# A decoder layer on one core: VectorE's mask and maximum ahead of the second rotary products, the swapped halves added behind the sums

## The chip, the core and the metric

The kernel runs on one core of a Trainium2 chip. The metric is the device time of one execution in microseconds (us). A core has five engines that run their own instruction streams and meet at semaphores: TensorE (matrix products; PE in the rows, PEld for its weight loads), VectorE (DVE), ScalarE (ACT), GpSimd (POOL) and SyncE (SP), which here only issues DMAs.

## The reference

A decoder layer on x of 32 x 64 x 256 in float32: self-attention along the axis of 32, then cross-attention with rotary positions to a context of 64 keys, then a quantised feed-forward layer. The part around the change is the cross-attention:

```python
q_nope = (q_c @ W_uq).reshape(b, lq, H, HD).transpose(0, 2, 1, 3)
q_rope = (q_c @ W_qr).reshape(b, lq, H, R).transpose(0, 2, 1, 3)
...
q_rope = _rope(q_rope, lq)      # concatenate([x1*cos - x2*sin, x1*sin + x2*cos])
k_rope = _rope(k_rope, lk)
scores = (einsum('bhqd,bkhd->bhqk', q_nope, k_nope) + einsum('bhqr,bkr->bhqk', q_rope, k_rope)) * scale
scores = jnp.where(good[:, None, :, :], scores, NEG)    # k_ids within LOOKBACK of seg_id
attn = jax.nn.softmax(scores, axis=-1)
out = jnp.einsum('bhqk,bkhd->bqhd', attn, v).reshape(b, lq, H * HD)
return out @ W_o
```

There are 16 heads, a rotary part of 64 numbers and a latent part of 64.

## The kernel before

The 2048 rows are 16 tiles of 128 rows. Stage A (steps of `step_a`) does the self-attention and writes its result to DRAM; stage B (steps of `step_b`) does the cross-attention and the feed-forward layer. In both, `sweep` runs a software pipeline of steps i = -2 to 19, and step i works on several tiles at once: on tile i+3 and i+2 (standardisation, compressed queries), on i+1 (queries), on i (scores and softmax), on i-1 (weighing of the values and projection) and on i-2 and i-3 (feed-forward). Every engine's order is written out by hand in its own `step_b`; there is no scheduler. What one engine needs of another it waits for on a semaphore that counts tiles, and buffers alternate between two halves with the parity p.

The pieces of step i of stage B that the change and the prediction speak of:

- TensorE, in this order: first rotary product of tile i+1 (L843, `wq_rope`, into bank 0), scores of tile i (L864, `scores_b`, which need `b_q_lat` and `b_q_rot`), second rotary product of i+1 (bank 1), turning of the softmax weights of i-1 (L873, `turn_p`), transpose of the next rows, first latent product of i+1 (L843, `wq_latent`; it overwrites bank 0 and so waits for `b_q_parts`), weighing of the values of i-1 (L889, `weigh_b`; it overwrites the banks of the scores and so waits for `b_masked` of tile i, and for `b_pt`, the turned weights), compressed queries of i+2, second latent product of i+1 (bank 1, waits for the second `b_q_parts`), projection of i-1 (L899) in two halves with a transpose of quantised rows between, and the feed-forward product.
- VectorE: residual of i-2 (L1118), `rope_queries` of i+1 for bank 0 (L1107 twice: times cosine into `qq`, times sine into `q_sin`), the feed-forward's last scaling, two standardisations (L1006), `rope_queries` for bank 1, `mask_b` of i (L1097), `row_max` (L1019), statistics (L998), quantisation of i-2 (L1122 to L1142), `add_rope` of i+1 (L1113: `qq` plus the swapped halves `q_sw`), `sums` of i (L1024) and `reciprocals` (L1029).
- SyncE: `swap_halves` of i+1 (L375) issues four DMAs of 128 KB that copy `q_sin` into `q_sw` with the halves exchanged, once both rotary pairs are done; then the store of a finished tile and the load of a new one.
- GpSimd: `submax` (L273, scores less maximum, after L1019), `normalise` (L281, exponentials times reciprocal, after L1029), and small operations of the standardisations.
- ScalarE: copies of the turned weights (L581), copies of the latent products (L597), the exponentials (L488) and others.

In the first steps there is less of this, and VectorE also rotates the keys of four groups of tiles (`rope_keys`, L1057 and L1060).

Of the kernel before, what the change touches and what calls it, by code (L numbers as in the profile page):

```python
# [43 lines left out]
def live(t):  # L44

    return 0 <= t < NT
# [21 lines left out]
def nth(t, p):  # L68

    return 8 * (t - p + 2)  # L70
# [9 lines left out]
def decoder_layer(nc, x, ctx_t, seg, w_qkv_t, w_out_t, w_kvc, w_kvc_t, w_dq, w_uq_t, w_qr,  # L80
                  w_uk_t, w_kr, w_uv_t, w_o, w_ff, b_ff, ident_c, causal_c, parity_c,
                  cos_c, sin_c, sin_q_c, kidx_c, x1_dram, out):
    with ExitStack() as ctx:  # L83
# [881 lines left out]
        def _(eng):  # L965
# [135 lines left out]
            def rope_queries(t, p, g):  # L1101
                eng.wait_ge(b_q_ps, 4 * t + g + 1)
                need(eng, b_s_ps, t - 1)
                need(eng, q_swapped, 64 * t)
                src = bank[g][:, :].rearrange("p (h q) -> p h q", q=N)
                for dst, table in ((qq[:, p, 1, 4 * g:4 * g + 4, :], cos_t), (q_sin[:, 4 * g:4 * g + 4, :], sin_q)):
                    last = eng.tensor_tensor(dst.rearrange("p h (b q) -> p (h b) q", b=BPT), src,  # L1107
                                             table[:, None, :].to_broadcast([P, HP, N]), ALU.mult)
                last.then_inc(b_q_parts, 1)

            def add_rope(t, p):
                eng.wait_ge(q_swapped, 64 * (t + 1))
                eng.tensor_tensor(qq[:, p, 1, :, :], qq[:, p, 1, :, :], q_sw[:, :, :], ALU.add).then_inc(b_q_rot, 1)  # L1113
# [37 lines left out]
            def step_b(i, p):  # L1151

                if i == -2:
                    statistics(0, p, xall[:, 0, :], x1_in[p], nth(0, p), stat, mv, b_stat, b_mean, b_xh)
                if live(i - 2):
                    residual_b(i - 2, p)
                    statistics(i - 2, p, x2[:, p, :], c_x2, i - 1, stat3, mv3, c_stat, c_mean, c_h)
                if live(i + 1):
                    rope_queries(i + 1, 1 - p, 0)
                if live(i - 3):  # L1160
                    finish(i - 3, 1 - p)
                if live(i + 2):
                    standardise(i + 2, p, xall[:, i + 2, :], mv, rstd, xh, b_rstd, b_xt_ps, i + 1, b_xh)
                if live(i - 2):
                    standardise(i - 2, p, x2[:, p, :], mv3, rstd3, h3, c_rstd, c_ssq, i - 3, c_h)
                if live(i + 1):
                    rope_queries(i + 1, 1 - p, 1)
                if live(i):
                    mask_b(i, p)
                    row_max(i, p, N, b_masked, b_max)  # L1170
                    if softmax_on_vector(i):
                        submax(eng, i, p, N, b_max, b_exp, b_diff)
                if live(i + 3):
                    statistics(i + 3, 1 - p, xall[:, i + 3, :], x1_in[1 - p], nth(i + 3, 1 - p), stat, mv, b_stat, b_mean, b_xh)
                if live(i - 2):
                    largest(i - 2, p)
                    quantise(i - 2, p)
                if i in (-2, -1):
                    rope_keys(i + 2)
                if i == -2:  # L1180
                    window_b()
                if live(i + 1):
                    add_rope(i + 1, 1 - p)
                if i in (-1, 0):
                    rope_keys(i + 3)
                if live(i):
                    sums(i, p, N, b_exp, b_sum)
                    reciprocals(i, p, b_sum, b_rec)
                    if softmax_on_vector(i):
                        normalise(eng, i, p, N, b_rec, b_pt_ps, 2, b_norm)  # L1190

            sweep(step_b)

# [52 lines left out]
```

## Time and profile before

| | us |
|---|---|
| median of 3 runs | 380.7 |
| lowest and highest | 380.15, 382.66 |
| the profiled execution's own time | 378.23 |
| its span, first to last instruction | 376.1 |
| TensorE matmuls busy | 329.7 (88%) |
| VectorE busy | 285.5 (76%) |
| GpSimd busy | 163.8 (44%) |
| ScalarE busy | 160.8 (43%) |

The mean granted clock of TensorE is 0.968 of full speed. Stage B begins at about 130 us and ends with the span. A timeline row gives the start from the span's beginning, the duration, the engine, the line, the operation and its tiles (output <- input), how many instructions are merged in the row, and in brackets the idle time of the engine just before it with what ended it.

### The profile page before, as it was taken

The page shows a single profiled execution, that of the slowest core. Times are in us where ns is not written, and L with a number is a line of the kernel's source. Part 1 is how long each engine was busy: PE and PEld are TensorE (multiplying, and loading weights), DVE is VectorE, ACT ScalarE, POOL GpSimd, SP SyncE. Part 2 cuts the span into 40 slices and gives each one's busy share as a digit, 9 for nine tenths or more (in the row PEclk, how much of TensorE's full clock was granted, in tenths as well). Part 3 has the DMA queues.
Part 4 walks back from the last instruction along what each step waited for, and adds up shares of the span by engine and source line. Part 5 has one row for each costly group of instructions (what it writes and reads, how often), then busy time and mean ns, then how long its engine had stood idle before and what let it go on. Part 6 is the DMA issues. An engine that isn't in the chain of part 4 may idle for free. (4 is left out here: it accounts for less than half of the span.)

```text
span 376.1 us, 14440 instructions
## 1 busy us (share of the span) xinstructions
PE 329.7 (88%) x6076; PEld 277.9 (74%) x6076; DVE 285.5 (76%) x585; ACT 160.8 (43%) x351; POOL 163.8 (44%) x214
## 2 busy tenths in 40 slices
PE   6949799998999999699999999999999999996661
PEld 5838677786877478688888897888889788875440
DVE  1557968786865377978889889889888988898713
ACT  1433444453534844145336335533633553364211
POOL 1433444444434210655455555655455565444202
PEclk9988999999999999899999999999999999999976
DMA  4592344111011242243033213303311330320000
GB/s 138 159 364 106 88 126 131 46 46 49 27 38 39 58 111 66 53 99 71 9 80 85 53 39 84 85 4 86 86 42 47 85 72 2 73 70 18 1 14 28
DMA packets 19199, 27.08 MB, mean 72 GB/s; under 512 B 5248, under 2 KB 15040, under 8 KB 19008
## 3 DMA queue, kind: packets, MB, share of 16 engines
q1 hardware_dynamic: 18572, 25.95, 25.2%
q8 instruction: 48, 0.79, 0.9%
q10 hardware_dynamic: 564, 0.21, 0.2%
q14 instruction: 15, 0.12, 0.1%
HBM read 12.53 MB, written 4.19 MB: 44 GB/s over the span
## 5 line engine op out<-in xcount | busy, mean ns | idle before, releaser
L273 POOL TENSOR_TENSOR sd<-sm,mx 128x512 f32<-128x512 f32 (+1 forms) x31 | 45.4, 1465 | 67.1 <-DVE mx L1019 67.1
L281 POOL TENSOR_TENSOR pn<-pe,ri 128x512 f32<-128x512 f32 (+1 forms) x31 | 45.4, 1464 | 54.2 <-DVE ri L1029 54.2
L899 PE MATMUL bank<-wvo,ctxo 128*128 128x256 f32 x256 | 63.4, 395 | 2.3 <-ACT ctxo L591 2.3
L899 PEld LDWEIGHTS bank<-wvo,ctxo 128*128 128x128 f32 x256 | 47.2, 194 | 9.8 <-ACT ctxo L591 3.8
L602 ACT ACTIVATE hsq<-late 128x256 f32<-128x256 f32 x16 | 6.7, 417 | 78.4 <-DVE late L1006 78.4
L864 PE MATMUL quad<-kall,qq 64*64 64x64 f32 x2048 | 35.4, 224 | 2.7 <-DVE qq L1113 2.3
L406 POOL TENSOR_TENSOR ve<-mv,ln_eps 128x1 f32<-128x1 f32 x48 | 12.6, 263 | 57.0 <-DVE mv L1001 57.0
L864 PEld LDWEIGHTS quad<-kall,qq 64*64 64x64 f32 x2048 | 33.0, 138 | 4.8 <-issue 3.2
L843 PE MATMUL bank<-qct,wq_rope 96*128 96x128 f32 x256 | 35.5, 283 | 0.4 <-ACT qct L586 0.4
L664 PE MATMUL bank<-xt,wqkv 128*128 128x128 f32 x256 | 34.6, 291 | 0.6 <-ACT xt L476 0.6
L843 PE MATMUL bank<-qct,wq_latent 96*128 96x128 f32 x256 | 33.9, 275 | 0.0
L664 PEld LDWEIGHTS bank<-xt,wqkv 128*128 128x128 f32 x256 | 31.5, 200 | 2.4 <-ACT xt L476 1.0
L843 PEld LDWEIGHTS bank<-qct,wq_rope 96*128 96x128 f32 x256 | 31.5, 194 | 2.2 <-ACT qct L586 0.6
L1024 DVE TENSOR_REDUCE rs<-pe 128x16 f32<-128x512 f32 (+1 forms) x32 | 30.0, 936 | 3.4 <-ACT pe L488 3.4
L843 PEld LDWEIGHTS bank<-qct,wq_latent 96*128 96x128 f32 x256 | 31.1, 192 | 0.4 <-issue 0.4
L1019 DVE TENSOR_REDUCE mx<-sm 128x16 f32<-128x512 f32 (+1 forms) x32 | 30.5, 953 | 1.1
L889 PE MATMUL quad<-pt,kvn 64*64 64x256 f32 x256 | 18.6, 403 | 13.2 <-issue 5.1
L488 ACT ACTIVATE pe<-sd 128x512 f32<-128x512 f32 (+1 forms) x32 | 27.0, 843 | 6.9 <-POOL sd L273 6.8
L408 POOL TENSOR_TENSOR rstd<-ve,neg_half 128x1 f32<-128x1 f32 x48 | 28.2, 588 | 3.8
L1107 DVE TENSOR_TENSOR qq<-bank,cos_t 128x512 f32<-128x512 f32 x32 | 22.0, 688 | 10.1 <-PE bank L843 9.9
L1013 DVE TENSOR_TENSOR sm<-quad,causal 128x512 f32<-128x512 f32 x16 | 11.0, 686 | 18.7 <-PE quad L699 18.7
L998 DVE BATCH_NORM_STATS2 stat<-xall 128x6 f32<-128x256 f32 x32 | 13.3, 417 | 14.5 <-DMA xall<-x 9.1
(111 smaller groups left out, 626.0 us busy)
## 6 DMA issues: line engine op xcount, KB each, us to landing
q_sw<-q_sin SPq DMA_DIRECT2D x64, 128.0 KB, 2.3
qq<-w_o SPq DMA_DIRECT2D x1, 2048.0 KB, 12.1
x_dram<-x SPq DMA_DIRECT2D x16, 128.0 KB
xall<-x_dram SPq DMA_DIRECT2D x16, 128.0 KB, 2.4
out<-res SPq DMA_DIRECT2D x16, 128.0 KB, 2.1
xall<-x SPq DMA_DIRECT2D x15, 128.0 KB
kall<-kall SPq DMA_DIRECT2D x8, 128.0 KB, 2.3
wqkv<-w_qkv_t SPq DMA_DIRECT2D x3, 256.0 KB, 5.3
```

Source lines behind the costliest of these rows:

```text
L273: eng.tensor_tensor(sd[:, p, 0:m].rearrange("p (h k) -> p h k", h=H), sm[:, p, 0:m].rearrange("p (h k) -> p h k", h=H), mx[:, p, :, None]. ...
L281: eng.tensor_tensor(pn[:, p, 0:m].rearrange("p (h k) -> p h k", h=H), pe[:, p, 0:m].rearrange("p (h k) -> p h k", h=H), ri[:, p, :, None]. ...
L408: eng.tensor_tensor(rt[:, p, :], vet[:, p, :], neg_half[:, :], ALU.pow).then_inc(done, 1)
L488: eng.activation(pe[:, p, 0:H * width], sd[:, p, 0:H * width], ACT.Exp, scale=scale).then_inc(done, 1)
L664: last = eng.matmul(dst[:, f, :], wqkv[:, k, (f0 + f) * P:(f0 + f + 1) * P], xt[:, p, k, :], start=k == 0, stop=k == KT - 1)
L843: last = eng.matmul(bank[g][:, h * P:(h + 1) * P], w[:, 4 * g + h, :], qct[:, p, :], start=True, stop=True)
L864: last = eng.matmul(quad[64 * b:64 * b + 64, 2 + s, N * h:N * h + N], qq[rows[s], p, part, h, 64 * b:64 * b + 64], kall[rows[s], s ^ part, ...
L889: last = eng.matmul(quad[rows[s ^ odd], 2 + odd, :].rearrange("p (h b q) -> p h b q", h=4, b=BPT)[:, :, b, :], kvn[rows[s], t, b, :], pv[r ...
L899: last = eng.matmul(b_y, ctxo[:, p, h, :], wvo[:, h, :], start=h == 0, stop=h == HP - 1)
L1019: eng.tensor_reduce(mx[:, p, :], sm[:, p, 0:H * width].rearrange("p (h k) -> p h k", h=H), AX.X, ALU.max).then_inc(done, 1)
L1024: eng.tensor_reduce(rs[:, p, :], pe[:, p, 0:H * width].rearrange("p (h k) -> p h k", h=H), AX.X, ALU.add).then_inc(done, 1)
L1107: last = eng.tensor_tensor(dst.rearrange("p h (b q) -> p (h b) q", b=BPT), src, table[:, None, :].to_broadcast([P, HP, N]), ALU.mult)
```

## The change

In VectorE's `step_b` the mask, the maximum (and for the last tile the subtraction) of tile i come ahead of `rope_queries(i + 1, 1 - p, 1)` instead of behind it, and `add_rope(i + 1, 1 - p)` comes at the end of the step, behind `sums`, `reciprocals` and, in the first steps, one rotation of keys. No other engine's code is touched.

```diff
                     standardise(i - 2, p, x2[:, p, :], mv3, rstd3, h3, c_rstd, c_ssq, i - 3, c_h)
-                if live(i + 1):
-                    rope_queries(i + 1, 1 - p, 1)
                 if live(i):
                     mask_b(i, p)
                     row_max(i, p, N, b_masked, b_max)
                     if softmax_on_vector(i):
                         submax(eng, i, p, N, b_max, b_exp, b_diff)
+                if live(i + 1):
+                    rope_queries(i + 1, 1 - p, 1)
                 if live(i + 3):
                     statistics(i + 3, 1 - p, xall[:, i + 3, :], x1_in[1 - p], nth(i + 3, 1 - p), stat, mv, b_stat, b_mean, b_xh)
...
                     window_b()
-                if live(i + 1):
-                    add_rope(i + 1, 1 - p)
                 if i in (-1, 0):
                     rope_keys(i + 3)
                 if live(i):
...
                         normalise(eng, i, p, N, b_rec, b_pt_ps, 2, b_norm)
+                if live(i + 1):
+                    add_rope(i + 1, 1 - p)
```

VectorE's order in the first half of step 2 and of each step up to 14, before and after. `late` is the standardised tile of the feed-forward, `bank1` the second rotary product, `sm` the masked scores, `mx` the maxima. Before:

```order
L1006 TENSOR_SCALAR late<-late,mv3,rstd3 128x256
L1107 TENSOR_TENSOR qq<-bank1,cos_t 128x512
L1107 TENSOR_TENSOR q_sin<-bank1,sin_q 128x512
L1097 TENSOR_TENSOR sm<-quad,window 128x1024
L1019 TENSOR_REDUCE mx<-sm 128x16
L998 BN_STATS stat<-xall 128x6
```

And after:

```order
L1006 TENSOR_SCALAR late<-late,mv3,rstd3 128x256
L1097 TENSOR_TENSOR sm<-quad,window 128x1024
L1019 TENSOR_REDUCE mx<-sm 128x16
L1107 TENSOR_TENSOR qq<-bank1,cos_t 128x512
L1107 TENSOR_TENSOR q_sin<-bank1,sin_q 128x512
L998 BN_STATS stat<-xall 128x6
```

The mask and the maximum have moved two instructions forward, the pair of rotary products two back.

The end of the same step on VectorE, from the quantised rows `xq` to the residual `late<-bank2,xall` of the next step; `rs` are the sums, `ri` the reciprocals. Before:

```order
L1142 TENSOR_SCALAR xq<-hc 128x256
L1113 TENSOR_TENSOR qq<-qq,q_sw 128x1024
L1024 TENSOR_REDUCE rs<-pe 128x16
L1029 RECIPROCAL ri<-rs 128x16
L1118 TENSOR_TENSOR late<-bank2,xall 128x256
```

And after:

```order
L1142 TENSOR_SCALAR xq<-hc 128x256
L1024 TENSOR_REDUCE rs<-pe 128x16
L1029 RECIPROCAL ri<-rs 128x16
L1113 TENSOR_TENSOR qq<-qq,q_sw 128x1024
L1118 TENSOR_TENSOR late<-bank2,xall 128x256
```

The addition is now the last instruction of the step, directly behind the reciprocal on which GpSimd's `normalise` waits.

Step 0 on VectorE, from its second rotary products (or mask) on; `kall` and `k_sw` are the keys of the last group. Before:

```order
L1107 TENSOR_TENSOR qq<-bank1,cos_t 128x512
L1107 TENSOR_TENSOR q_sin<-bank1,sin_q 128x512
L1097 TENSOR_TENSOR sm<-quad,window 128x1024
L1019 TENSOR_REDUCE mx<-sm 128x16
L998 BN_STATS stat<-xall 128x6
L1001 BN_AGGR mv<-stat 128x2
L1113 TENSOR_TENSOR qq<-qq,q_sw 128x1024
L1057 TENSOR_TENSOR kall<-kall,cos_t 64x512
L1057 TENSOR_TENSOR k_sw<-k_sw,sin_t 64x512
L1060 TENSOR_TENSOR kall<-kall,k_sw 64x512
L1024 TENSOR_REDUCE rs<-pe 128x16
L1029 RECIPROCAL ri<-rs 128x16
```

And after:

```order
L1097 TENSOR_TENSOR sm<-quad,window 128x1024
L1019 TENSOR_REDUCE mx<-sm 128x16
L1107 TENSOR_TENSOR qq<-bank1,cos_t 128x512
L1107 TENSOR_TENSOR q_sin<-bank1,sin_q 128x512
L998 BN_STATS stat<-xall 128x6
L1001 BN_AGGR mv<-stat 128x2
L1057 TENSOR_TENSOR kall<-kall,cos_t 64x512
L1057 TENSOR_TENSOR k_sw<-k_sw,sin_t 64x512
L1060 TENSOR_TENSOR kall<-kall,k_sw 64x512
L1024 TENSOR_REDUCE rs<-pe 128x16
L1029 RECIPROCAL ri<-rs 128x16
L1113 TENSOR_TENSOR qq<-qq,q_sw 128x1024
```

Here the addition, on which the scores of step 1 wait, has moved behind three instructions on keys and behind the sums and reciprocal.

## Rows read from the trace of the kernel before

**Rows 1.** The page's busy time, share of the span and instructions of two engines.
```profile
PE 329.7 (88%) x6076; PEld 277.9 (74%) x6076; DVE 285.5 (76%) x585; ACT 160.8 (43%) x351; POOL 163.8 (44%) x214
```
**Rows 2.** Window, step 2 to 14: length, busy PE, PEld, DVE, ACT, POOL, clock, DMA, GB/s.
```profile
168.91:327.53 158.62, 151.31 (x2521) 133.61 (x2520) 140.49 (x286) 73.13 (x156) 84.60 (x106) 1.00 0.25 59
```
**Rows 3.** Groups of the same window, TensorE: busy, mean ns, idle before and its releasers.
```profile
L889 PE MATMUL quad<-pt,kvn 64*64 64x256 f32 x192 | 13.4, 387 | 7.3 <-issue 5.1 <-DVE sm L1097 2.2
```
**Rows 4.** Timeline, TensorE, one step from its scores on.
```profile
221.77 2.14 PE L864 MATMUL quad<-kall,qq 64*64 64x64 f32 x128
...
225.92 1.06 PE L843 MATMUL bank<-qct,wq_latent 96*128 96x128 f32 x8
...
227.55 1.09 PE L889 MATMUL quad<-pt,kvn 64*64 64x256 f32 x16 [0.57 <-issue]
...
229.09 1.06 PE L843 MATMUL bank<-qct,wq_latent 96*128 96x128 f32 x8
```
**Rows 5.** Timeline, VectorE, the same step from its residual to the next step's.
```profile
220.76 0.42 DVE L1118 TENSOR_TENSOR late<-bank,xall 128x256 f32<-128x256 f32 x1
...
225.03 0.69 DVE L1107 TENSOR_TENSOR qq<-bank,cos_t 128x512 f32<-128x512 f32 x1 [0.78 <-PE bank L843]
...
226.24 1.21 DVE L1097 TENSOR_TENSOR sm<-quad,window 128x1024 f32<-128x1024 f32 x1
...
227.48 1.22 DVE L1019 TENSOR_REDUCE mx<-sm 128x16 f32<-128x1024 f32 x1
...
232.54 1.21 DVE L1024 TENSOR_REDUCE rs<-pe 128x16 f32<-128x1024 f32 x1
...
233.79 0.25 DVE L1029 RECIPROCAL ri<-rs 128x16 f32<-128x16 f32 x1
...
233.96 0.40 DVE L1118 TENSOR_TENSOR late<-bank,xall 128x256 f32<-128x256 f32 x1
```
**Rows 6.** Timeline, ScalarE and GpSimd, the same step.
```profile
225.47 1.09 ACT L581 ACTIVATE pt<-quad 128x512 f32<-128x512 f32 x2 [0.44 <-PE quad L873]
...
230.72 1.06 ACT L488 ACTIVATE pe<-sd 128x1024 f32<-128x1024 f32 x1
...
234.12 1.91 POOL L281 TENSOR_TENSOR pn<-pe,ri 128x1024 f32<-128x1024 f32 x1 [2.55 <-DVE ri L1029]
```
**Rows 7.** Timeline, issues of the swap and the additions that waited for it, two steps.
```profile
160.56 2.44 SPq L375 DMA_DIRECT2D q_sw<-q_sin  x4
...
164.74 1.23 DVE L1113 TENSOR_TENSOR qq<-qq,q_sw 128x1024 f32<-128x1024 f32 x1 [1.17 <-DMA q_sw<-q_sin]
...
186.67 2.41 SPq L375 DMA_DIRECT2D q_sw<-q_sin  x4
...
192.35 1.23 DVE L1113 TENSOR_TENSOR qq<-qq,q_sw 128x1024 f32<-128x1024 f32 x1 [0.54 <-DMA q_sw<-q_sin]
```
**Rows 8.** Timeline, VectorE and GpSimd, additions that met work of the other engine.
```profile
150.64 1.90 POOL L273 TENSOR_TENSOR sd<-sm,mx 128x1024 f32<-128x1024 f32 x1 [12.33 <-DVE mx L1019]
...
151.38 2.24 DVE L1113 TENSOR_TENSOR qq<-qq,q_sw 128x1024 f32<-128x1024 f32 x1 [0.16 <-DMA q_sw<-q_sin]
...
164.85 1.17 POOL L406 TENSOR_TENSOR ve<-mv,ln_eps 128x1 f32<-128x1 f32 x1
```
**Rows 9.** Timeline of steps 0 to 2, with a window of 155 to 158 us.
```profile
148.08 1.23 DVE L1097 TENSOR_TENSOR sm<-quad,window 128x1024 f32<-128x1024 f32 x1 [1.32 <-PE quad L864]
...
153.72 3.15 PE L864 MATMUL quad<-kall,qq 64*64 64x64 f32 x128 [2.30 <-DVE qq L1113]
...
159.24 1.09 PE L873 MATMUL quad<-ident,pn 128*128 128x128 f32 x8 [0.80 <-POOL pn L281]
...
168.91 2.10 PE L864 MATMUL quad<-kall,qq 64*64 64x64 f32 x128
...
155.00:158.00 3.00, 3.00 (x77) 2.88 (x70) 2.93 (x5) 0.00 (x0) 0.72 (x1) 0.53 0.02 5
```
**Rows 10.** Timeline, the weighing after the last scores.
```profile
344.87 1.09 PE L889 MATMUL quad<-pt,kvn 64*64 64x256 f32 x16 [1.43 <-ACT pt L581]
```

## The prediction

> **What bounds the kernel now.** I read the page's busy shares first: TensorE 88%, VectorE 76% over the whole span [rows 1]. Shares of the span say little here, so the next view is a window over the steady part of stage B, from the scores of step 2 to those of step 14. It lasts 158.62 us for 12 steps, 13.22 us each; TensorE works 151.31 of them at the full granted clock (1.00), VectorE 140.49 [rows 2]. TensorE idles 7.3 us there, and the groups of instructions put all 7.3 of it in front of one line, L889, the weighing of the values [rows 3]. So TensorE is the bound, and one wait is all that stands between it and 12.61 us a step (151.31 / 12).
>
> The view of groups calls 5.1 us of that idle time "issue" and 2.2 us VectorE's masked scores; the timeline settles what it is. In one step (times from the start of its scores at 221.77) the first latent product ends at 5.21 (225.92 + 1.06) and the weighing starts at 5.78; the mask L1097 ends at 5.68 (226.24 + 1.21) [rows 4, 5]. The other wait of the weighing, ScalarE's second copy of the turned weights, is over at 4.79 (225.47 + 1.09) [rows 6]. The wait is therefore the mask: it stands on VectorE behind the second pair of rotary products, which itself waited 0.78 us for the second rotary matmuls [rows 5], while the scores it needs were complete at 2.14.
>
> **What the change does in a steady step.** It adds and removes no instruction; three engines and all the queues keep their order. VectorE's mask and maximum go ahead of the second rotary pair, and the addition of the swapped halves (L1113) goes behind sums and reciprocal.
>
> The mask. VectorE runs without a gap from the residual at -1.01 to the end of the pair before, and the only idle time after it is the 0.78 us; so the mask can start at (225.03 - 0.78) - 221.77, about 2.5, and ends at 3.7 [rows 5]. The weighing then waits for nothing later than TensorE's own 5.2: the gap of this step, 0.57 us [rows 4], closes, and those of all 12 steps are 7.3 us [rows 3]. The ends are 0 (the gap is issue time after all) and 7.3; I take 6.9, near the upper end, because VectorE's part after it also moves (the quantised rows come about as close to their transposes as before).
>
> The rotary pair. It starts about 2.4 us after the mask (226.24 + 1.21 + 1.22 and a short step), so it ends at 6.5 instead of 4.55. TensorE's second latent product needs it at 6.75 (7.32 now, less the 0.57) [rows 4]: just hidden, by 0.2 us. Were that cover gone, the whole softmax of the step would slide with it.
>
> The addition. Behind it the chain of the softmax goes: latent product at 6.75, ScalarE's exponentials end 2.69 us after that (now 7.32 and 230.72 + 1.06 = 10.01) [rows 4, 6], the sums follow, and the reciprocal 1.25 us after their start (232.54, 233.79) [rows 5]; so the reciprocal starts at 10.7 and the addition would issue at 10.9 and end at 12.1, where the next scores start at 12.6. That fits, by 0.4 us. VectorE's own loop is 233.96 - 220.76 - 0.78 = 12.42 us with no idle time [rows 5], under 12.61: it doesn't become the bound, by 0.2 us.
>
> The swap on the DMA queue is issued when the rotary pair ends, which is now 6.5 instead of 4.55. Where the addition waited for it, it came 4.18 us after the first issue (160.56 to 164.74) [rows 7]: landing at 10.7, and the addition issues at 10.9. But in two of the steps from 2 to 14 it came 5.68 us after (186.67 to 192.35 in one of them) [rows 7], and that lands at 12.2.
>
> What a late swap costs is more than the lateness, as the addition now stands beside GpSimd's normalisation, which starts 0.08 us after the reciprocal ends (233.79 + 0.25, 234.12) and takes 1.91 us [rows 5, 6]. The trace shows the two kinds of work excluding each other: the addition issued at 151.38 during GpSimd's subtraction (150.64 to 152.54) took 2.24 us instead of 1.22, its end 1.08 us behind GpSimd's; and GpSimd's tiny addition issued at 164.85, 0.11 us into VectorE's, took 1.17 us [rows 7, 8]. First come goes first. If the swap has landed, VectorE comes first: its next instruction issues 0.17 us after the reciprocal starts (233.79, 233.96), GpSimd's 0.33 us after, and GpSimd waits harmlessly, since the turning of the weights is not due until 3.0 in the next step. If not, the normalisation holds from 11.0 to 12.9, the addition ends at 14.0, and the next scores start at 14.1 instead of 12.6: 1.5 us, and about 0.3 us more in the step after, whose VectorE work is late. I count two such steps, as now: +3.6 us (ends: 0 and, if every step loses, the rival below).
>
> The Trainium skill (SBUF — State Buffer, section "SBUF: two separate sides") says the same as a rule: VectorE with two SBUF inputs and a GpSimd instruction that reads SBUF take an exclusive lock for the whole instruction, and whichever starts first blocks the other. The 2.24 us agree. Without such a lock a late swap would cost 0.9 us, since the addition would follow its landing at 12.2 at once and end at 13.4; with it, 1.5.
>
> **The first steps** have the old order for a reason that the new one gives up. In step 0 the scores are done only at about 148.0, where the mask starts [rows 9]; the second rotary pair of step 1 was done by then, and now follows mask and maximum, ending at 148.08 + 2.4 + 1.3 = 151.8. The latent product waits for it until 151.9, the exponentials end at 154.6, and the addition for the scores of step 1 issues at 156.0 (+1.42, for sums and reciprocal) instead of 151.38. It ends at 157.2: scores of step 1 at 157.3 instead of 153.72, 3.6 us later [rows 9]. Not all of it stays: the mask of step 1, late behind rotary products before (160.5), now runs as soon as these scores end; the turning of the weights no longer waits for GpSimd until 159.24; and the weighing's wait goes. Following TensorE on (4.6 us from the scores of step 1 at the clock granted there, 0.53 in 155 to 158 us [rows 9], then 9.7 less 0.5 to the next scores) gives 171.2 for the scores of step 2, against 168.91: +2.3. TensorE also idles 2.2 us more before it, so more of its work may run at the lower of its levels, 1.2 GHz: I add 0.2 and take +2.5. In this step the swap lands at 151.8 + 4.2 = 156.0, and the addition waited for it here before too [rows 8]: a close race with GpSimd, which would start at 156.2, and if lost it adds 1.9 us. I take it as just won; the bounds are 1.5 and 5.
>
> **The last steps.** In step 14 the scores of 15 hang on the addition at the end of the softmax and come some 0.3 us earlier than now; the weighing after them, which waits 1.43 us for ScalarE [rows 10], follows with as much again. Together -0.6 (0 to -1).
>
> **Sum.** +2.5 - 6.9 + 3.6 - 0.6 = -1.4 us. The profiled execution took 378.23 us (span 376.1, 2.1 around it), 2.5 under the median of the runs shown, 380.7. I carry the difference over to the median: 379.3 us.
>
> **Rivals.**
> (a) The whole gain: no swap is late in the new place (the late ones were two of thirteen, and they move with the schedule) and the first steps cost 2.5. Then -6.9 + 2.5 - 0.6 = -5.0: 375.7 us. For it: the gap is all of TensorE's idle time. Against: margins of 0.2 us in three places.
> (b) Slower: the swap loses against the normalisation in many steps. Place: L1113 on VectorE; price 1.5 us for each step lost; it decides from a landing 0.3 us later than 10.7, which is where GpSimd starts. After a lost step VectorE is late and the next swap lands at 11.1 against 11.25, so a loss could repeat or alternate. Alternating: 6 x 1.8 - 6.9 + 4.4 - 0.6 = +7.7, 388 us; in every step, 12 x (14.1 - 13.2) + 4.4, +15, 396 us. For it: the margin is 0.3 us and two steps already show landings 1.5 us late. Against: the period bounds the loop, since from one addition's issue to the next swap's landing VectorE and the queue need 12.5 us (addition to residual 1.1, residual to mask 3.5, mask to rotary pair 2.4, the pair 1.3, the swap 4.2), and TensorE's loop is 12.61.
> (c) The gap at L889 is issue time and stays, while the first steps pay: +2.5 to +4.4, 384 us. The mask's end, 0.10 us ahead of the weighing, speaks against it.
> (d) VectorE becomes the bound through a wait for the exponentials that it can't catch up: 12.9 us a step, half the gain; 382 us, inside the middle case.
>
> **Chances.** The forecast with (d) 0.44; (a) 0.28; (b) 0.20; (c) 0.08. About 1% of 380.7, 3.8 us, is what a measurement of this kernel can tell from no change. (a) gives faster 0.28; the forecast and (d) are the 0.44; (b) and (c) make slower 0.28. The range from 374.5 to 388.5 takes in (a), (c) and the alternating form of (b), and leaves out a loss in every step. The forecast's own range is 377 to 383.
>
> **What would show it.** Right: no idle time at L889 in steps 2 to 13; scores 12.6 us apart; L1113 1.2 us long and L281 on GpSimd beginning with it and stretched to about 3 us; one to three steps with L1113 near 3 us or issued after L281, each followed by TensorE idle 1.5 us ahead of L864; the scores of step 2 2 to 3 us later than now. Wrong: L1113 behind L281 in more than four steps (b), idle time still at L889 (c), TensorE waiting at the second latent product for L1107, or a first loss in step 0 of over 5 us.

## The result, and the profile after

| | before | changed |
|---|---|---|
| median of 4 runs, us | 380.42 | 388.45 |
| lowest and highest | 377.59, 382.66 | 387.33, 391.25 |
| the profiled execution's own time | 378.23 | 387.33 |
| its span | 376.1 | 385.2 |
| mean granted clock | 0.968 | 0.956 |

The changed kernel takes 1.0226 times as long (95% interval 1.0138 to 1.0313): 8.0 us more, where 1.4 less was forecast (379.3). The two profiled executions differ by 9.1 us, 1.1 more than the medians do. In some executions a kernel, whichever it is, falls into a slower state; all ratios in this text are taken from the others, so they can differ a little from the ratio of two medians.

The page's busy time of the changed kernel (it answers to [rows 1]) shows nothing of it: TensorE works 3.3 us more, VectorE 0.4 less, and GpSimd's 7 us more come from its normalisation L281, which now stands beside the addition (2.76 us in the step below, 1.91 before [rows 6]).

```profile
PE 333.0 (86%) x6076; PEld 280.5 (73%) x6076; DVE 285.1 (74%) x585; ACT 160.2 (42%) x351; POOL 171.0 (44%) x214
```

The window from the scores of step 2 to those of step 14, as [rows 2], lasts 162.72 us instead of 158.62. The scores of step 2 start 4.44 us later than before (173.35 against 168.91), and what follows step 14's takes 0.5 us more: 4.44 + 4.10 + 0.5 are the 9.1.

```profile
173.35:336.07 162.72, 153.36 (x2521) 134.58 (x2521) 141.41 (x286) 72.82 (x156) 94.05 (x106) 0.99 0.24 58
```

The groups of TensorE in the same window, as [rows 3]: the idle time before the weighing L889 has gone from 7.3 us to nothing, and 7.9 have come up at the scores, L864, which had none.

```profile
L864 PE MATMUL quad<-kall,qq 64*64 64x64 f32 x1536 | 27.2, 221 | 7.9 <-issue 7.8
...
L889 PE MATMUL quad<-pt,kvn 64*64 64x256 f32 x192 | 13.1, 389 | 0.0
```

Where it sits at L864 only the timeline tells. Two rows of step 2 of the changed kernel, and then step 6, as [rows 4, 5]:

```profile
173.35 1.50 PE L864 MATMUL quad<-kall,qq 64*64 64x64 f32 x86
176.80 1.13 PE L864 MATMUL quad<-kall,qq 64*64 64x64 f32 x42 [1.95 <-issue]
...
226.56 0.25 DVE L1029 RECIPROCAL ri<-rs 128x16 f32<-128x16 f32 x1
226.73 1.16 DVE L1113 TENSOR_TENSOR qq<-qq,q_sw 128x1024 f32<-128x1024 f32 x1
226.90 2.76 POOL L281 TENSOR_TENSOR pn<-pe,ri 128x1024 f32<-128x1024 f32 x1 [3.01 <-DVE ri L1029]
...
228.49 1.97 PE L864 MATMUL quad<-kall,qq 64*64 64x64 f32 x118
...
231.69 0.44 PE L864 MATMUL quad<-kall,qq 64*64 64x64 f32 x10 [1.23 <-issue]
...
232.17 1.23 DVE L1097 TENSOR_TENSOR sm<-quad,window 128x1024 f32<-128x1024 f32 x1 [0.88 <-PE quad L864]
```

The addition ends at 227.89, 0.6 us ahead of the scores at 228.49. The scores start on time. But after 118 of their 128 matmuls TensorE stands still for 1.23 us, with nothing left to wait for: between the first matmul and the last there is no semaphore wait in the code. Six steps show such a stop, always in L864: step 2 (1.95 us, after 86 matmuls), 3 (0.72, after 126), 6 (1.23, after 118), 9 (1.44, after 110), 12 (1.07, after 101) and 15 (1.55, after 108). Of the other steps from 2 to 13, four are whole, 12.49 or 12.50 us long (4, 7, 10 and 11), step 5 takes 12.88 with no stop in its rows, and steps 8 and 13 take 13.97, by lost races with GpSimd (below).

What comes in during a stop is seen in the DMA view. In 226.5 to 230.5 us of the changed kernel (40 slices of 0.1 us; the first row is the busy share, the second the queues):

```profile
DMA  7685310000000000000000000700000000000000
...
q8 instruction: 1, 0.02, 1.9%
```

A single packet of instructions, at 229.0, 1.1 us after the addition's end; TensorE goes on 2.7 us after the packet. For the whole execution the profile's page has `q8 instruction: 48, 0.79, 0.8%`: 48 packets of 16 KB, beside 12152 instructions of TensorE and at most 585 of any other engine listed, so the queue is taken to be TensorE's. The same view of the kernel before, 219.5 to 223.5 us around the same step's scores (221.77):

```profile
DMA  0000000000000800000000000000000000000000
...
q8 instruction: 1, 0.02, 2.2%
```

Here it came at 220.8, ahead of the scores; the addition had ended at 219.31, 2.5 us ahead of them:

```profile
218.09 1.22 DVE L1113 TENSOR_TENSOR qq<-qq,q_sw 128x1024 f32<-128x1024 f32 x1
```

Matmul 119 was due at 223.7, 2.9 us after the packet: no stop, with 0.2 us to spare. So the reading is: a packet that holds the end of the scores isn't fetched before the wait in front of them is over. From the wait's end to the packet it is 1.1 us here and 1.0 to 1.2 in the other stops, from the packet to the next matmul 2.7 here and 2.3 to 2.6 in the others. A border further forward isn't held: the packet for the scores of step 4, which start at 203.12, comes, by the order of the packets, at 196.5, and step 4 has no stop. The Trainium skill (Runtime: NRT & Kernel Launch, section "Instruction fetch mechanics") says that an engine's instructions are streamed in blocks of 16 KiB, 256 instructions, and calls the cost mostly hidden. The 48 packets for 12152 instructions agree with the size (253 each); the stops don't agree with the hiding.

The lost races with GpSimd are there too, as the prediction described them, in steps 0, 8 and 13; each delays the scores of the step after. Those of step 0 and step 8, by engine:

```profile
156.34 2.96 DVE L1113 TENSOR_TENSOR qq<-qq,q_sw 128x1024 f32<-128x1024 f32 x1
...
156.33 1.90 POOL L281 TENSOR_TENSOR pn<-pe,ri 128x1024 f32<-128x1024 f32 x1 [2.08 <-DVE ri L1029]
...
159.41 3.69 PE L864 MATMUL quad<-kall,qq 64*64 64x64 f32 x128 [4.86 <-issue]
...
265.91 1.90 POOL L281 TENSOR_TENSOR pn<-pe,ri 128x1024 f32<-128x1024 f32 x1 [2.60 <-DVE ri L1029]
...
266.28 2.61 DVE L1113 TENSOR_TENSOR qq<-qq,q_sw 128x1024 f32<-128x1024 f32 x1 [0.45 <-DMA q_sw<-q_sin]
...
268.99 1.85 PE L864 MATMUL quad<-kall,qq 64*64 64x64 f32 x110 [1.42 <-issue]
```

In step 0 GpSimd was first by 0.01 us, and the addition took 2.96 us instead of 1.16; the scores after it start at 159.41.

### The profile page after: what moved, and what is told of

It is laid out like the page before. It is cut to its first block and busy times, and to the rows that moved or that the text cites. A ratio compares the mean times of both kernels' runs of the same rounds, so it can differ in the third digit from the quotient of the medians.

```text
span 385.2 us, 14440 instructions
## 1 busy us (share of the span) xinstructions
PE 333.0 (86%) x6076; PEld 280.5 (73%) x6076; DVE 285.1 (74%) x585; ACT 160.2 (42%) x351; POOL 171.0 (44%) x214
## 5 line engine op out<-in xcount | busy, mean ns | idle before, releaser
L281 POOL TENSOR_TENSOR pn<-pe,ri 128x512 f32<-128x512 f32 (+1 forms) x31 | 55.6, 1794 | 62.0 <-DVE ri L1029 62.0
L864 PE MATMUL quad<-kall,qq 64*64 64x64 f32 x2048 | 37.5, 227 | 16.2 <-issue 16.1
L864 PEld LDWEIGHTS quad<-kall,qq 64*64 64x64 f32 x2048 | 34.3, 141 | 19.4 <-issue 18.0
L406 POOL TENSOR_TENSOR ve<-mv,ln_eps 128x1 f32<-128x1 f32 x48 | 10.6, 221 | 63.6 <-DVE mv L1001 63.6
L843 PE MATMUL bank<-qct,wq_rope 96*128 96x128 f32 x256 | 36.7, 290 | 0.4 <-ACT qct L586 0.4
L843 PEld LDWEIGHTS bank<-qct,wq_rope 96*128 96x128 f32 x256 | 32.5, 199 | 2.3 <-ACT qct L586 0.6
L408 POOL TENSOR_TENSOR rstd<-ve,neg_half 128x1 f32<-128x1 f32 x48 | 27.4, 572 | 3.8
L1097 DVE TENSOR_TENSOR sm<-quad,window 128x1024 f32<-128x1024 f32 x16 | 19.5, 1222 | 10.3 <-PE quad L864 10.3
L581 ACT ACTIVATE pt<-quad 128x512 f32<-128x512 f32 x32 | 17.3, 594 | 21.5 <-PE quad L873 21.0
```

What stands on the lines that cost most here:

```text
L281: eng.tensor_tensor(pn[:, p, 0:m].rearrange("p (h k) -> p h k", h=H), pe[:, p, 0:m].rearrange("p (h k) -> p h k", h=H), ri[:, p, :, None]. ...
L408: eng.tensor_tensor(rt[:, p, :], vet[:, p, :], neg_half[:, :], ALU.pow).then_inc(done, 1)
L581: eng.activation(pt[:, p, 512 * s:512 * s + 512], quad[:, s, :], ACT.Copy).then_inc(b_pt, 1)
L843: last = eng.matmul(bank[g][:, h * P:(h + 1) * P], w[:, 4 * g + h, :], qct[:, p, :], start=True, stop=True)
L864: last = eng.matmul(quad[64 * b:64 * b + 64, 2 + s, N * h:N * h + N], qq[rows[s], p, part, h, 64 * b:64 * b + 64], kall[rows[s], s ^ part, ...
L1097: eng.tensor_tensor(sm[:, p, :].rearrange("p (h s k) -> p h s k", h=HP, s=2), quad[:, 2:4, :].rearrange("p s (h k) -> p h s k", h=HP), win ...
```

## The experiments

Times are medians; each ratio is to the kernel before, run on the same chip beside it, with its 95% interval. Line numbers above 860 shift by a few where a kernel has more or fewer lines.

**Each half of the change alone.** The mask ahead, the addition in its old place:

```diff
+                if live(i + 1):
+                    add_rope(i + 1, 1 - p)
                 if i in (-1, 0):
                     rope_keys(i + 3)
...
-                if live(i + 1):
-                    add_rope(i + 1, 1 - p)
```

> The first half of the change alone: mask and maximum ahead of the second rotary pair, the addition of the swapped halves (L1113) back ahead of the sums. My theory of the changed kernel (read-ahead): TensorE's scores wait for L1113, which now ends only 0.4 to 0.6 us before they are due; TensorE's instruction stream cannot run ahead of that wait, the instruction packets whose turn falls behind it come late, and TensorE stops 0.7 to 2 us in the middle of L864 in some 7 steps. Rival (traffic): those packets come late because the swap, the store and the load of a step now run up to 2 us nearer to the scores on the same DMA engines. Here VectorE itself waits 1.3 to 1.5 us for the swap in each step, so the step is 13.6 to 13.9 us and the kernel slower than before by 5 to 10 us: 386 to 390 us. Read-ahead: L1113 ends over 1.5 us before the scores, no idle time inside L864 (under 1 us in all). Traffic: the swap stands where it stands in the changed kernel, so gaps of some us in all remain.

395.81 us (394.24 to 398.34), 1.0438 (1.0375 to 1.0500). The time is nearly 6 us above the expected range. VectorE now stands waiting for the swap, 1.5 us in each step, which makes the steps 13.8 us as expected:

```profile
229.83 1.22 DVE L1113 TENSOR_TENSOR qq<-qq,q_sw 128x1024 f32<-128x1024 f32 x1 [1.53 <-DMA q_sw<-q_sin]
```

The rest was a miss: the addition's end (231.05) is only 0.49 us ahead of the scores (231.54), since TensorE's own chain slides with VectorE, and the stops are there again (0.96, 0.26, 1.06, 1.53, 1.52 and 0.70 us in steps 3, 5, 6, 9, 12 and 15). So the addition had to move if the mask did: alone, the first half is the worst kernel of all.

The addition behind, the mask in its old place:

```diff
+                if live(i + 1):
+                    rope_queries(i + 1, 1 - p, 1)
                 if live(i):
                     mask_b(i, p)
...
-                if live(i + 1):
-                    rope_queries(i + 1, 1 - p, 1)
```

> The second half of the change alone: the addition behind sums and reciprocal, the mask in its old place behind the second rotary pair. The gap of 0.6 us at L889 stays, a step is 13.2 us; the swap is issued at 4.6 us after the scores' start and landed long before the addition, so no race with GpSimd is lost in the steady part. Read-ahead: L1113 ends about 1 us before the scores instead of 2.5 to 3, so packets come 0.5 us behind where the changed kernel has them at the earliest, and L864 shows gaps again, but shorter: 0 to 0.8 us each, 1 to 4 us in all; 382 to 386 us. Traffic: store, load and swap are where they were before, so no gap inside L864; 380 to 382 us.

392.06 us (391.20 to 392.81), 1.0352 (1.0308 to 1.0395). Two theories of the stops were open: that the later swap's DMA traffic holds the instruction packets up, or that the wait does. Here swap, store and load stand where they always stood, and the stops are after the same matmuls:

```profile
227.32 1.97 PE L864 MATMUL quad<-kall,qq 64*64 64x64 f32 x118
230.17 0.44 PE L864 MATMUL quad<-kall,qq 64*64 64x64 f32 x10 [0.88 <-issue]
```

1.69, 0.77, 0.88, 1.00, 1.40 and 1.55 us in steps 2, 3, 6, 9, 12 and 15. So the late traffic isn't needed for the stops. The size was underestimated, by 6 us at the least: of the 13.0 us that the profiled execution takes more than before, 2.8 stand ahead of step 2 and 3.5 behind step 14, and the steps between take 165.35 us, 6.7 more than before, as the weighing still waits for the mask, which now waits for later scores.

**The wait taken away.** In the changed kernel the scores don't wait for the addition, which writes elsewhere; the swapped halves are left out of the scores.

```diff
             def scores_b(t, p):
...
-                eng.wait_ge(b_q_rot, t + 1)
...
-                eng.tensor_tensor(qq[:, p, 1, :, :], qq[:, p, 1, :, :], q_sw[:, :, :], ALU.add).then_inc(b_q_rot, 1)
+                eng.tensor_tensor(q_sw[:, :, :], qq[:, p, 1, :, :], q_sw[:, :, :], ALU.add).then_inc(b_q_rot, 1)
```

> The changed kernel, but the addition writes its sum into q_sw and TensorE's scores no longer wait for it: the swapped halves are left out of the queries' rotary part; every instruction and DMA stays with its size. Read-ahead: the gaps inside L864 (8 us in all in the changed kernel) go, and so do the stops ahead of L864 after a lost race; 12.5 to 12.7 us a step, 371 to 376 us. Traffic: swap, store and load are where the changed kernel has them, so the gaps inside L864 stay at 6 to 8 us and the time falls only by the lost races, to 383 to 386 us.

376.21 us (373.58 to 378.38), 0.9935 (0.9903 to 0.9967). All instructions run, the swap is as late as before, the additions meet GpSimd as before (2.59 and 1.66 us in two steps), and no stop is left; the groups of TensorE from step 2 to 14:

```profile
L863 PE MATMUL quad<-kall,qq 64*64 64x64 f32 x1536 | 25.4, 220 | 0.0
```

The window is 154.05 us against 162.72. The packet of step 6 comes at 222.0, now 0.6 us ahead of the scores (222.58), though the addition ends as late as in the changed kernel. With the late swap in place and no stop, the traffic alone doesn't make them either. One wait, which in ten of twelve steps was over before the scores were due, costs the changed kernel that, races included.

The same in the kernel before, with the scores waiting for the mask of the tile before instead (whose banks they overwrite), the swapped halves again left out:

```diff
-                eng.wait_ge(b_q_rot, t + 1)
+                need(eng, b_masked, t)
```

> The kernel before with the addition writing into q_sw and the scores waiting for the mask of the tile before instead of the addition (the swapped halves are left out of the queries, as in e3_no_rot_wait; the mask ends over 7 us before the scores). Read-ahead: in the old order the addition is over 2.3 us before the scores are due, its wait costs nothing in a steady step, and nothing is to be had by taking it away: 13.2 us a step as before; only the wait of 2.3 us at the scores of step 1 and the gap of 0.43 us inside the last scores go: 0 to 2.5 us off, 376 to 379 us. If the wait cost something in every step, whatever its time, more than 3 us would go.

381.44 us (379.81 to 383.19), 1.0073 (1.0040 to 1.0107): slower, where no change or a gain was expected. From step 2 to 14 it takes 158.81 us (158.62 before): with the wait over 2.3 us early there was nothing to gain in the loop. The loss is ahead of it. The scores of step 1 run 2.25 us earlier, and TensorE then waits in one piece for GpSimd, after which its work runs at 1.2 GHz (granted clock 0.50) for some 5 us. Its wait in the timeline:

```profile
159.37 1.97 PE L873 MATMUL quad<-ident,pn 128*128 128x128 f32 x8 [4.71 <-POOL pn L281]
```

The window over what follows, with its clock:

```profile
160.00:165.00 5.00, 5.00 (x33) 3.97 (x31) 3.67 (x7) 2.07 (x4) 1.88 (x2) 0.50 0.56 130
```

Before, the same wait was 0.80 us [rows 9], and the granted clock from 160 to 165 us was 1.00: the low clock was there too, but on the scores of step 1 and ahead of GpSimd's end, where the wait behind hid it. The scores of step 2 start at 171.29 instead of 168.91. A second part of the expectation failed: the stop in the last scores, 0.43 us before, did not go with the wait but is 0.58 us here, so something else than the addition's wait holds it; what, is open.

**A wait added to the kernel before.** If a wait that ends about 1 us early is enough, it must show in a kernel that has none of the change. From step 3 on the scores also wait for the reciprocal:

```diff
                 eng.wait_ge(b_q_rot, t + 1)
+                if t > 2:
+                    eng.wait_ge(b_rec, t)
```

> The kernel before with one wait more on TensorE and nothing else: from step 3 on the scores also wait for VectorE's reciprocal of the tile before, which ends about 0.9 us before the scores are due anyway. No wait, no instruction and no DMA of the other engines moves. By read-ahead the bare presence of a late wait is what costs: TensorE's instruction packets come about 0.9 us after the reciprocal's end where their turn falls behind the wait, and L864 shows gaps of 0.2 to 1.2 us in some 5 steps (3, 6, 9, 12, 15), 3 to 5 us in all: 382 to 386 us. If a wait that is over before the scores are due costs nothing (any theory in which the swap, the port or the queues cause the gaps), the time is that of the kernel before within 1 us and no step has a gap it had not.

383.38 us (381.40 to 384.64), 1.0102 (1.0045 to 1.0159), as expected. The reciprocal ends at 219.11, 1.05 us ahead of the scores, and the stops are in steps 3, 6, 9, 12 and 15:

```profile
220.16 1.96 PE L866 MATMUL quad<-kall,qq 64*64 64x64 f32 x117
222.98 0.44 PE L866 MATMUL quad<-kall,qq 64*64 64x64 f32 x11 [0.85 <-issue]
```

The places are the changed kernel's, but for one or two matmuls (117 and not 118 here). The packet is at 220.3, 1.2 us after the reciprocal's end, and TensorE goes on 2.7 us after it: the lags of the changed kernel.

The same with the sums, which end 0.3 us earlier (`b_sum` instead of `b_rec`):

> The same with the sums in place of the reciprocal: the added wait is over about 1.2 us before the scores are due, 0.3 us earlier than in e5_wait_rec. Read-ahead: the same steps show gaps, each 0.2 to 0.3 us shorter than with the reciprocal, 1 to 4 us in all; 380 to 384 us. Any theory without read-ahead: as the kernel before.

385.58 us (381.96 to 387.32), 1.0153 (1.0074 to 1.0231). The stops in steps 6 and 9 are shorter as they should be (0.24 and 0.86 us, against 0.85 and 1.04), but the median isn't lower; the intervals of the two overlap, and no difference in time is shown. In the profiled executions the steps from 2 to 14 take 161.88 us here and 162.90 with the reciprocal (158.62 before), 1.0 less as it should be, while the scores of step 2 start 2.2 us later (168.81 and 166.59), ahead of the first added wait.

**The places moved.** If the stops come from the borders of instruction blocks, instructions put in far ahead must move them. 32 small products are added at TensorE's start in the changed kernel, ahead of stage A:

```diff
+            for n in range(32):
+                eng.matmul(quad[0:32, n % 4, 0:32], ones[0:32, 0:32], ones[0:32, 0:32], start=True, stop=True)
```

> The changed kernel with 32 small products of 32x32 more on TensorE at its very start, where it waits for data: 32 weight loads and 32 products, 64 instructions, and nothing else. If the gaps inside L864 stand where TensorE's instructions change from one fetched packet to the next, they keep to places in the instruction stream, not to the work: the same steps 2, 3, 6, 9, 12 and 15 show them after 32 products fewer (86, 126, 118, 110, 101 and 108 become 54, 94, 86, 78, 69 and 76). Any theory by data, port or queue leaves the counts as they are. The time isn't at issue; 386 to 394 us.

One execution, 389.35 us. The stops left steps 3, 6, 9 and 12 altogether. They are now in step 1 (after 105 matmuls), 4 (102), 7 (94), 11 (125) and 14 (117):

```profile
202.75 1.74 PE L866 MATMUL quad<-kall,qq 64*64 64x64 f32 x102
205.82 0.62 PE L866 MATMUL quad<-kall,qq 64*64 64x64 f32 x26 [1.34 <-issue]
...
243.66 1.62 PE L866 MATMUL quad<-kall,qq 64*64 64x64 f32 x94
246.58 0.79 PE L866 MATMUL quad<-kall,qq 64*64 64x64 f32 x34 [1.30 <-issue]
```

**The races taken away.** Sums, addition, reciprocal: the addition starts before anything can release GpSimd.

```diff
                 if live(i):
                     sums(i, p, N, b_exp, b_sum)
+                if live(i + 1):
+                    add_rope(i + 1, 1 - p)
+                if live(i):
                     reciprocals(i, p, b_sum, b_rec)
...
-                if live(i + 1):
-                    add_rope(i + 1, 1 - p)
```

> The changed kernel with the addition between the sums and the reciprocal: GpSimd's normalisation waits for the reciprocal and so can no longer take the port ahead of the addition. Both theories: L1113 is 1.2 us in every step; the three additions of 2.3 to 3.0 us (steps 0, 8 and 13) go, a late swap costs only its lateness, 1 to 1.5 us less each: 383 to 386 us. The addition ends 0.1 us earlier than in the changed kernel, so by read-ahead nearly all of the gaps inside L864 stay (6 to 8 us in all), by traffic all of them. If lost races were what made the change slow, the time would come back to 380 or under.

382.43 us (381.24 to 385.35), 1.0109 (1.0051 to 1.0168). No addition takes over 1.23 us, and L281 is back at 1.90 us; the time is just under the expected range. The stops are still there though the addition ends earlier (0.84 us ahead of the scores at 222.73), 0.99 us in step 6; they are 1.45, 0.48, 0.99, 1.80, 1.12 and 1.55.

```profile
220.68 1.21 DVE L1113 TENSOR_TENSOR qq<-qq,q_sw 128x1024 f32<-128x1024 f32 x1
221.81 0.24 DVE L1029 RECIPROCAL ri<-rs 128x16 f32<-128x16 f32 x1
```

The races, with the earlier addition, are so worth 1.0226 less 1.0109, about 4.4 us, as an estimate: the two intervals overlap. This order only from step 2 on, and the old one in the first steps:

```diff
-                if live(i + 1):
+                if live(i + 1) and i < 2:
                     add_rope(i + 1, 1 - p)
...
+                if live(i + 1) and i >= 2:
+                    add_rope(i + 1, 1 - p)
```

The diff is against the kernel before. Not shown: the rotary pair keeps its old place for i < 2 and has the new one from i = 2 on, and the reciprocals stand behind the addition as in the kernel above.

> The order of e4_add_then_recip from step 2 on, the order of the kernel before up to step 1. My account of the changed kernel has 4.4 us lost by the scores of step 2, in the first steps (addition behind sums and keys, plus the race with GpSimd). Then the scores of step 2 are back at 0 to 0.5 us from where the kernel before has them, and the time is 2 to 4 us under e4_add_then_recip: 378 to 381 us, with the gaps inside L864 unchanged (7 us in all from step 2 on). If the first steps' delay is taken up again later, the time stays at that of e4_add_then_recip.

378.88 us (374.95 to 382.21), 0.9974 (0.9930 to 1.0018). The order of the first steps is worth 1.0109 less 0.9974, 5.1 us: in the profiled executions the scores of step 2 start 1.4 us earlier (168.67 against 170.06), and the loop to step 14 takes 156.11 us instead of 159.55, the stop of step 2 (1.45 us) among what is gone.

The same, with the addition in two halves and a wait for the second in the middle of the scores:

```diff
+                    if h == 4:
+                        eng.wait_ge(b_q_rot, 2 * t + 2)
...
+                for part in (slice(0, 4), slice(4, HP)):
+                    eng.tensor_tensor(qq[:, p, 1, part, :], qq[:, p, 1, part, :], q_sw[:, part, :], ALU.add).then_inc(b_q_rot, 1)
```

Not shown: the scores' first wait asks for the first half only, and the swap's for both.

> e7_from_step2 with the addition in two instructions of 512 columns and the scores waiting for them separately, ahead of head pair 0 and ahead of head pair 4. Read-ahead: the first wait is over 0.6 us earlier, the second about a us before its heads; the gaps in L864 shrink from 1.0 to 1.8 us to 0 to 1.2 us each, 2 to 5 us in all instead of 7, and the time falls to 373 to 378 us, under the kernel before. If the gaps are bound to the moment at which the whole addition ends, nothing changes against e7_from_step2.

378.33 us (373.42 to 381.26), 0.9933 (0.9884 to 0.9983), less than expected. The stops shrink (0.21, 0.45, 0.81, 0.57, 1.55), and the loop takes 153.82 us, 2.3 less. But in the profiled execution step 2 starts 2.9 us later (171.54): the scores of step 1 ran faster, the wait for GpSimd behind them was 2.94 us in one piece, and what follows ran at 1.2 GHz, as in the experiment without a wait above.

**Enough room for the wait.** Now the swap itself goes in two parts, each issued as soon as its rotary pair is done; the first half of the addition stands ahead of the sums, the second between sums and reciprocal. The mask is ahead of the second pair in steps 2 to 13 only.

```diff
-                eng.wait_ge(b_q_parts, 2 * t + 2)
-                need(eng, b_q_rot, t)
+                eng.wait_ge(b_q_parts, 2 * t + g + 1)
+                need(eng, b_q_rot, 2 * t - 1 + g)
...
-                    eng.dma_start(q_sw[to, :, :], q_sin[half, :, :]).then_inc(q_swapped, 16)
+                    eng.dma_start(q_sw[to, 4 * g:4 * g + 4, :], q_sin[half, 4 * g:4 * g + 4, :]).then_inc(q_swapped[g], 16)
...
                 if live(i + 1):
-                    add_rope(i + 1, 1 - p)
+                    add_rope(i + 1, 1 - p, 0)
+                    if not steady:
+                        add_rope(i + 1, 1 - p, 1)
...
+                    if steady:
+                        add_rope(i + 1, 1 - p, 1)
```

Not shown: the scores' two waits as in the experiment above, the moved mask, and on SyncE the store of a finished tile, which is now issued between the two parts of the swap.

> An attempt at the gain: the swap in two parts, the four DMAs of bank 0's heads (64 KB each) issued right behind the first rotary pair and those of bank 1's behind the second, the addition in two parts with a wait of TensorE's for each; from step 2 to step 13 the mask and maximum ahead of the second pair, the first part of the addition ahead of the sums, the second between sums and reciprocal; in the other steps the order of the kernel before. Read-ahead: the first wait is over 2.5 us before the scores, the second some 2 us before its heads, so the gaps inside L864 fall from 7 to 8 us to under 2 in all; 12.5 to 12.7 us a step, 369 to 375 us. If TensorE's stream is held by other waits as much, 376 to 379 us.

372.65 us (368.18 to 375.20), 0.9837 (0.9796 to 0.9878): faster than both kernels. The window from step 2 to 14:

```profile
166.87:317.31 150.44, 150.44 (x2522) 132.64 (x2521) 138.92 (x298) 72.78 (x156) 82.83 (x106) 1.00 0.24 63
```

And the groups of its scores and its weighing:

```profile
L868 PE MATMUL quad<-kall,qq 64*64 64x64 f32 x1537 | 25.9, 220 | 0.0
...
L893 PE MATMUL quad<-pt,kvn 64*64 64x256 f32 x192 | 13.2, 389 | 0.0
```

TensorE is busy for the whole 150.44 us, with no idle time at either line. For the scores of step 5 the two parts of the addition end at 201.31 and 203.03, 3.0 and 1.3 us ahead of the scores (204.35), and the wait for the second stands in their middle, a microsecond further on. (The profiled execution is the fastest of the six, 4.5 us under their median.) To know what the mask has to do with it, the same kernel with the mask in its old place:

```diff
-                if live(i + 1) and not steady:
+                if live(i + 1):
                     rope_queries(i + 1, 1 - p, 1)
...
-                if steady:
-                    rope_queries(i + 1, 1 - p, 1)
```

> e10_split_swap with mask and maximum back behind the second rotary pair in all steps: what the mask's place is worth by itself when the addition disturbs nothing. Both theories: the gap of 0.57 us at L889 is back in the steps 2 to 13, 6.5 to 7.3 us more than e10_split_swap, near the kernel before: 377 to 381 us.

380.39 us (377.45 to 382.99), 1.0015 (0.9974 to 1.0056). The window is 158.64 us, and the 7.3 us stand before the weighing again:

```profile
L893 PE MATMUL quad<-pt,kvn 64*64 64x256 f32 x192 | 13.4, 387 | 7.3 <-issue 5.2 <-DVE sm L1101 2.2
```

So the mask's place is worth 8.2 us of the loop, and splitting the swap, with the store moved, by itself nothing.

## Why the prediction was wrong

Point by point, by its own steps:

- The mask, -6.9 in the loop: right in kind, a little small. The idle time before L889 is gone in all twelve steps, and an untouched step takes 12.49 us where 12.61 was forecast. 12 x 12.49 = 149.9 is 8.7 under the 158.62 before, and the last pair of experiments gives 8.2, both above the 7.3 that was given as the upper end. They also settle that the gap called "issue" was the mask, against rival (c).
- The rotary pair hidden by 0.2 us, VectorE's loop of 12.42 under TensorE's: right. TensorE waits nowhere for L1107 in the loop, and rival (d) didn't come.
- The late swaps, +3.6 for two: the number and the cause right, the price 2.9 in their own steps. Steps 8 and 13 lose the race, by swaps that landed 4.86 and 5.22 us after their first issue, and each makes TensorE idle 1.4 us and the step 1.5 us longer (13.97). The Trainium skill's rule for the lock (SBUF — State Buffer, section "SBUF: two separate sides"), that whichever starts first blocks the other, agrees with these rows: 2.61 and 2.25 us, and 2.76 for GpSimd where VectorE was first. Rival (b) gave the right sign and nearly the right time (388), but by losing every other step, which didn't happen; that the stated range, up to 388.5, just takes in the measured 388.45 is luck, as its upper end was made for that rival.
- The first steps, +2.5: off by 1.9. The times up to the reciprocal came out within 0.1 us (latent product 152.00, sums 154.74, reciprocal 155.99), but the race that was taken as just won was lost by 0.01 us, and the scores of step 1 came at 159.41 instead of 157.3. The price for that, 1.9, was in the bounds; the choice was the mistake. All in all step 2 starts 4.44 us late.
- The last steps, -0.6: they came to +0.5, with a stop of 1.55 us in step 15 where 0.43 had been before.
- The step that failed is in the part on the addition: "That fits, by 0.4 us." It did fit, by 0.6, and the scores started on time. What had been priced at nothing was that a wait which is over shortly before its time holds back the instructions behind it. The stops in steps 2, 3, 6, 9 and 12 add up to 6.4 us. With what follows them (a lower clock after the one in step 2: 0.54 in 177 to 180 us, where before it was 1.00) these five steps are 9.5 us over 12.49, step 5 is 0.4 over, and the two races make 2.9: together 12.8, which against the 8.7 gained give the +4.1 of the window.

Sum as forecast: +2.5 - 6.9 + 3.6 - 0.6 = -1.4. As measured in the profiled pair: +4.4 - 8.7 + 2.9 + 9.9 + 0.5 = +9.0. One missing term makes most of the difference, and the first steps another 1.9.

That the wait causes the stops is shown from three sides: without it they go, in the kernel before an added one brings them, and they move with the instructions ahead. That the packet is what TensorE waits for rests on the lags (2.3 to 2.7 us from packet to the next matmul in each stop) and on the packet's coming early where the wait is gone; it was not tested by itself. Also open is what holds the stop in the last scores when the addition's wait is gone.

## What to carry to other kernels

A wait that the profile shows at zero is not free when what it waits for ends only shortly before it is due: here 0.1 to 1.3 us of lead cost 0.2 to 2 us in about every third step, and 2.3 us of lead nothing. So before moving a producer towards its consumer, look for the slack left in front of the consumer and count how long a piece of instruction stream follows the wait; then buy slack back, by splitting producer and transfer so that half is ready early. Of two instructions that exclude each other, let the one on the critical path start before the other is released (the addition ahead of the reciprocal), and leave the first steps of a pipeline in their own order when their limits are others.

## What the runs showed of the hardware

- TensorE can stop inside a run of matmuls that has no wait in it, as "issue", for 0.2 to 2.0 us; the places are fixed by the count of instructions ahead of them, and a packet of 0.02 MB on the instruction queue comes 2.3 to 2.7 us before it goes on.
- The lead that was needed in step 6 can be estimated from the rows. From the wait's end to the matmul after the stop it took 3.80 us in the changed kernel (227.89 to 231.69), 3.87 with the reciprocal waited for (219.11 to 222.98) and 3.44 with the addition alone moved (226.73 to 230.17). Less the 1.97 of the matmuls ahead of the border, that is a lead of 1.5 to 1.9 us; the kernel before had 2.5 there, and no stop.
- An idle stretch of TensorE of 2.9 us in one kernel and of 4.7 in another was followed by some 5 us of matmuls at 1.2 GHz (granted clock 0.50). Where these stand on the path, the stretch costs more than its length; by this a kernel with one wait less was slower, by 0.7%.
